# Down stage: row transfers issued one by one between the weight transfers of their queue

### Which function is being tuned?

```python
x = L0_attn_X
xn = _layernorm(x, axis=-1)
x = x + _L0_attn_ref(xn, ...) + _L0_ffn_ref(xn, ...)

def _L0_ffn_ref(hidden_state, gate_w, gate_scale, up_w, up_scale, down_w, down_scale):
    ...
    Wg = _dequant(gate_w, gate_scale)          # (w - 128) * scale
    Wu = _dequant(up_w, up_scale)
    Wd = _dequant(down_w, down_scale)
    g = jnp.einsum('bsh,ih->bsi', hidden_state, Wg)
    u = jnp.einsum('bsh,ih->bsi', hidden_state, Wu)
    h = jax.nn.silu(g) * u                     # 8192 wide
    return jnp.einsum('bsi,hi->bsh', h, Wd)    # 2048 wide
```

### Which lines change?

Rounds 1 to 7 of the row transfers: instead of all seven behind one weight transfer (m = 2, 18, 26, ... 58), the first two follow that weight and one more follows each of the next five weights. The order of the rows becomes 1, 2, 6, 7, 5, 3, 4, and each still waits for the same count of the product that frees its buffer. A wait for the first stores of `hops` is added ahead of round 1. Round 0 is left as it was.

```diff
 ORDER = (1, 2, 6, 5, 7, 3, 4)
+LATER = [(1, 2), (6,), (7,), (5,), (3,), (4,)]
...
             if m == 6:
                 e.wait_ge(self.s_hst, 16 * 32)
             self.load_dw(e, m)
+            part = m % 8 - 2
             if m == 2:
-                for k in ORDER:
+                e.wait_ge(self.s_hst, 16 * 8)
+            if m < 8:
+                for k in LATER[part]:
                     self.load_h(e, 1, k)
-            if m % 8 == 2 and m >= 18:
-                for k in ORDER:
-                    e.wait_ge(self.s_dp[k], m - 10)
+            elif m >= 18 and part >= 0:
+                for k in LATER[part]:
+                    e.wait_ge(self.s_dp[k], m - part - 10)
                     self.load_h(e, m // 8, k)
```

### Where does the old version spend its time?

The page is one execution under the profiler, slowest core; times in us unless marked ns, Lnnn a source line. Parts: engine busy times, 40 slices in busy tenths (PEclk is TensorE's granted clock), DMA queues, the critical chain, the costliest instruction groups (busy, mean ns, idle before and its releaser), DMA issues.

```text
span 2389.6 us, 37163 instructions; the slowest of 8 cores (2368.2 to 2389.6 us)
## 1 busy us (share of the span) xinstructions
PE 2185.6 (91%) x10984; PEld 1091.5 (46%) x10984; DVE 1506.1 (63%) x1802; ACT 1054.8 (44%) x1551; POOL 872.6 (37%) x704
## 2 busy tenths in 40 slices
PE   4458999999999999689999999999999969888889
PEld 2334565564656556234444444444444424333334
DVE  5441767777686776660566565656566559777776
ACT  4234656566665656531222222222222255555554
POOL 1232243414233320512233333333343335555555
PEclk9788999999999999899999999999999989999999
DMA  8442132222222200633333434343424363444333
GB/s 257 160 132 63 43 87 72 58 59 58 76 60 83 72 23 6 207 119 128 116 145 127 149 120 156 112 164 110 166 111 166 115 201 117 137 152 145 133 133 159
DMA packets 112527, 280.47 MB, mean 117 GB/s; under 512 B 10064, under 2 KB 47056, under 8 KB 101840
## 3 DMA queue, kind: packets, MB, share of 16 engines
q1 hardware_dynamic: 112336, 278.10, 35.4%
HBM read 232.45 MB, written 45.61 MB: 116 GB/s over the span
## 4 chain that ended last, share of the span: by engine, by line
PE 83%; DMA 6%; SPq 3%; DVE 3%; issue 3%; ACT 1%; POOL 1%; DVEq 0%; ACTq 0%; POOLq 0%
PE bank L771 32%; PE bank L807 13%; PE bank L551 13%; PE bank L546 9%; PE bank L604 4%; PE bank L641 4%; DMA dw<-dwq 3%; PE bank L706 2%; SPq L445 2%; DMA wof<-wop 1%; DVE bst L855 1%; PE bank L655 1%; PE bank L587 1%; DMA xns<-xnst 1%; ACT xn L1177 1%
## 5 line engine op out<-in xcount | busy, mean ns | idle before, releaser
L1247 ACT ACTIVATE ebig<-bank,biasc 128x512 bf16<-128x512 f32 x512 | 351.0, 688 | 295.1 <-PE bank L604 285.8
L807 PE MATMUL bank<-hb,dw 128*128 128x512 bf16 x1792 | 404.7, 390 | 64.7 <-ACT da L1353 61.1
L771 PE MATMUL bank<-xop,wsum 128*128 128x512 f16 x2048 | 447.2, 379 | 0.0
L551 PE MATMUL bank<-xn,wbf 128*128 128x512 bf16 x1536 | 386.8, 382 | 6.9 <-ACT xn L1177 6.9
L771 PE MATMUL bank<-xop,raw 128*128 128x512 f16 x1536 | 336.9, 379 | 0.0
L807 PEld LDWEIGHTS bank<-hb,dw 128*128 128x128 f16 x1792 | 178.3, 100 | 291.0 <-issue 91.5
L771 PEld LDWEIGHTS bank<-xop,wsum 128*128 128x128 f16 x2048 | 200.4, 98 | 241.6
L1465 POOL CAST wbf<-wf 128x512 bf16<-128x512 f32 x192 | 200.4, 1071 | 275.2 <-DMA wf<-wip 144.0
L546 PE MATMUL bank<-wbf,xn 128*128 128x256 bf16 x2048 | 259.3, 276 | 32.9 <-POOL wbf L1465 27.5
L546 PEld LDWEIGHTS bank<-wbf,xn 128*128 128x128 bf16 x2048 | 202.5, 99 | 100.3 <-issue 36.2
L1144 DVE SCALAR_TENSOR_TENSOR out_acc<-bank,dsc_sb,out_acc 128x512 f32<-128x512 f32 x256 | 178.1, 745 | 101.9 <-PE bank L807 97.6
(11 more groups left out here) (111 smaller groups left out, 2552.2 us busy)
## 6 DMA issues: line engine op xcount, KB each, us to landing
raw<-guq SPq DMA_DIRECT2D x64, 1024.0 KB, 7.5
wf<-wip SPq DMA_DIRECT2D x192, 256.0 KB, 4.1
dw<-dwq SPq DMA_DIRECT2D x64, 512.0 KB, 4.7
hops<-hop SPq DMA_DIRECT2D x32, 896.0 KB, 7.2
hb<-hops SPq DMA_DIRECT2D x56, 512.0 KB, 8.7
xt<-xb SPq DMA_DIRECT2D x16, 1024.0 KB, 9.9
wof<-wop SPq DMA_DIRECT2D x64, 256.0 KB, 3.7
xtt<-xtp SPq DMA_DIRECT2D x32, 256.0 KB, 7.4
```

The source lines that it names most:

```text
L551: m = e.matmul(self.pj[n % 2][:, :], self.wbf[0 if kind[0] == "Q" else 1][:, c * 256 + half:c * 256 + half + 128], self.xn2[t][:, c * 512: ...
L771: mm = e.matmul((two if k in (2, 7, 4) else one)[:, :], src[:, o + c * 128:o + c * 128 + 128], self.xop[XOP[k]][:, c * 512:c * 512 + 512], ...
L807: mm = e.matmul((two if k in (2, 7, 4) else one)[:, :], self.dw[m % 8][:, o + c * 128:o + c * 128 + 128], self.hb[r % 2][:, XOP[k] * 2048 ...
L1247: e.activation(self.ebig[:, kb * 512:kb * 512 + 512], self.psc[n % 2][:, :], AF.Exp, bias=self.biasc[g % 2][:, hh:hh + 1], scale=SCALE).th ...
```

### How fast was the old version?

| what | value |
|---|---|
| median of three runs | 2403.24 us |
| the profiled execution: its time, its span | 2391.13 us, 2389.6 us |
| TensorE busy, share of the span | 91% |
| VectorE / ScalarE / GpSimd busy | 63% / 44% / 37% |
| L807 (down products) busy; idle before them | 404.7 us; 64.7 us, of it 61.1 us for ACT da L1353 |
| L1341 (ScalarE centres a weight) busy; idle before it | 125.1 us; 68.0 us for DMA dw<-dwq |
| one weight transfer dw, median to landing | 4.7 us |
| one row transfer hb, median to landing | 8.7 us |

### Did it help?

Change in run time: -2.8%.

The kernel with the change takes 2334.1 us (median of four runs, 2332.89 to 2336.6), the one before 2399.47 us over its four runs. The ratio is 0.9723, 95% interval 0.969 to 0.9757: faster by 2.8%, some 65 us. In some executions of these kernels the cores of one die show a lower granted clock and the time is longer; such executions are left out of the times and ratios here.

What follows compares the result with a forecast made beforehand. TensorE was taken to bound the down stage except for seven eviction waits of 61.1 us; 41.6 plus about 10 us gave 51 us saved, with the clock's perhaps 5 us offset by remaining waits: 2351 us, range 2334 to 2374.

Steps and rivals of the forecast that it cites:

- The path: Down stage: weight queued behind seven rows lands late, ScalarE waits for it, its eviction is late, TensorE waits 61.1 us in all.
- the landing forecast for the change: Weight behind the rows, later rounds: with two rows ahead it lands five transfers, about 10 us, earlier, near 2025.5.
- The idle time: TensorE's waits for the eviction, down stage: nearly all of 41.6 us over six rounds and about 10 of 19.5 at the start.
- The clock: TensorE after a wait, down stage: clock stays lower for a while; without waits perhaps 5 us back, offset by remaining microsecond waits.
- The strongest way to no gain: Three later pairs per round: rows make the second weight some 3 us late in each, 54 us; time stays about 2405 us.
- The price of a row: Queue ahead of the late weight: 19.3 and 20.4 us for nine transfers, about 2 us for each beyond the first.

### Why was the prediction right in its direction and short in its size?

**The main cause.** In each of the six later rounds of the kernel before, seven row transfers stood in the one queue ahead of a weight that was wanted about 10 us later and landed 15.4 to 19.3 us after the issue of its pair's first weight. ScalarE, which works in a fixed order, waited for it with the evictions behind it, and TensorE waited 5.3 to 9.2 us for those, 41.6 us in all on the slowest core. With only two rows ahead of that weight it landed within 8.7 us in the pair read, and none of these waits is left on the slowest core. That it was this place in the queue, and not the burst of traffic, is shown by the kernel with the seven rows still together but one place later, behind the weight: it took 2340.5 us, against 2338.7 us with the rows of the later rounds alone spread and 2390.25 us for the kernel before in the same comparison. The full change took 2334.1 us.

**The path, right.** The prediction read the chain as weight behind seven rows, ScalarE's centring, eviction, TensorE, and took all of it for time of the critical path. On one core, the slowest before, the idle and busy time saved in the down products is 65.1 us and the span fell by 65.4 us. One reading of it was loose: ScalarE was said to begin its wait at 2026.36 us, which is when the late weight was issued. ScalarE ended the centring before it at 2024.87 us, 0.6 us ahead of the landing forecast for the change. That did no harm: in all twelve stalls read TensorE's stall was the landing, counted from the issue of the pair's first weight, less about 10.1 us, and the forecast had the landing at 9.3.

**The idle time, right.** It was put at 51 us (nearly all of 41.6 us, and about 10 of the 19.5 us at the start). On that same core the down products' idle time fell by 52.4 us: the later stalls by all of their 41.6, the one at the start from 19.5 to 7.4 us. Averaged over the eight cores, spreading the start alone took 8.7 us off the wait. The forecast was drawn from the core with the longest waits for the eviction, 61.1 us where the mean over the eight cores is 53.8; that mean fell by 44.5 us, to 9.3.

**The clock, the step that failed.** The prediction allowed "perhaps 5 us" for the clock that stands lower after a wait, and set it off in full against waits of a microsecond that might remain, so that the clock stood in the sum at nothing. On core 3 the busy time of the down products fell by 12.7 us, from 404.7 to 392.0 (13.4 from the slowest core before to the slowest after), and after the start of the stage TensorE's waits for the eviction came to 0.6 us at most on any core. The number had been readable before: 37.70 us at a granted clock of 0.94 hold 0.06 x 37.70 = 2.3 us of loss, and six such stalls make 13.6 us. Finer windows of the kernel before, over the first of these stalls (stretch, length, busy time by engine with TensorE first, granted clock, DMA share, GB/s), show how the loss is made:

```profile
2029.00:2038.20 9.20, 0.04 (x1) 0.01 (x1) 2.32 (x4) 2.70 (x3) 0.00 (x0) 0.70 0.85 311
2038.20:2040.00 1.80, 1.77 (x5) 0.68 (x6) 0.00 (x0) 0.46 (x1) 1.72 (x2) 0.50 0.02 5
2040.00:2042.00 2.00, 2.00 (x6) 0.62 (x5) 0.00 (x0) 0.74 (x2) 1.63 (x2) 0.50 0.00 0
2042.00:2044.00 2.00, 2.00 (x9) 0.83 (x8) 0.57 (x1) 0.64 (x1) 1.55 (x2) 0.78 0.00 0
2044.00:2046.00 2.00, 2.00 (x11) 0.94 (x10) 1.79 (x5) 0.69 (x2) 0.11 (x1) 1.00 0.00 0
```

The clock is 0.70 in the stall, 0.50 in the first 3.8 us after it and 1.00 from 6 us after it on. The two levels are 1.2 and 2.4 GHz, so a mean of 0.94 was no steady state but about 4.5 us of half clock. Runs of 164 matmuls behind a long stall took 37.1 to 38.1 us in the kernel before, 37.66 in the mean, and 35.57 us in other kernels of this case where the clock stayed up: 2.1 us for each stall.

The Trainium skill, "TensorE: Matmul & The Clock Gate", in the part on the HAM clock gate, says that the gate knows only these two rates and goes to the lower one when the engine has been idle, and to the higher after it has been busy. The trace agrees: the fine windows read 0.50 and 1.00, with mixed ones between.

So on core 3 it was 52.4 + 12.7 = 65.1 us against the 51 us forecast. The range was placed too high, in part for the same reason: its low end, 2334, left the measured 2334.1 us only just inside.

**A second part of the 17 us was the starting point, not the mechanism.** The saving was taken off 2403.24 us, the median of three runs, while the execution whose rows were read had taken 2391.13 us. Seven later runs of the same kernel had a median of 2390.25 us. From profiled execution to profiled execution the time fell by 58.2 us, from 2391.13 to 2332.89. That is 6 us more than the 52 taken off; the other 11 us are the 12.1 us by which the median stood above its profiled execution before, less 1.2 us of the same kind after.

**The strongest way to no gain did not happen.** It had the second weight 3 us late in each of three pairs a round. The later pairs carry 2 MB each, and the second weight was there in time: on the slowest core ScalarE has no wait for a weight after the start of the stage. On the other cores it has 0.3 to 5.2 us of such waits in all, none longer than 2.1 us, and they reach TensorE as 0.6 us at most.

**The price of a row was not one number.** The prediction divided one landing of 19.3 us by its nine transfers and took 2 us each. In a kernel with four rows ahead of the weight instead of seven (ratio 0.9855), three rows fewer took 5.6 us off the first of the six stalls, 3.3 off the second and about 4 us off the last four, 1.4 us for a row. That did not hurt the forecast of the full change, which had slack, but it did hurt that of this middle case: stalls of 1.6 to 4.9 us where 0 to 3.2 were expected.

The Trainium skill, "DMA: Bandwidth & Descriptors", in "Queues, rings and completion order", says that each DMA engine takes the descriptors of a ring in their order. This case's trace agrees as far as it can show it: in the kernel before, the weight behind the rows landed at 2035.42 us, 9.06 us after its own issue where the median is 4.7, and the last of the seven rows, issued at 2023.97 us, landed 10.2 us later, ahead of it.

**What stays open.** The kernel with the start alone spread measured 0.9994 (0.9963 to 1.0025), although its trace has 8.7 us less waiting. Its span averaged over the cores was some 5 us shorter; whether the rest reaches the end isn't settled. Nor was anything tried on the wait at the start that remains, 10.6 us on the slowest core.

### What carries over to other kernels?

On a queue that serves several consumers, look for the transfer with the earliest deadline and count what stands ahead of it; moving it ahead of a block, or the block behind it, can bring nearly as much as spreading the block (here 49.8 us against 51.5). If an engine works in a fixed order, a late input of a side task holds up the main path: here the stall was the landing less 10.0 to 10.1 us in all twelve cases read. Price a stall of TensorE by its length and by the matmuls behind it, and read the granted clock in windows of a few us, since a mean of 0.94 over 38 us can be a full clock with 4.5 us at half. And take a forecast saving off the time of the execution whose rows were read as well as off the median: here the two differed by 12.1 us.

### What did the runs show of the hardware that I had not expected?

- Each long stall of TensorE cost about 2.1 us more than its length: 12.7 us of busy time over six on core 3. The stalls of 5.3 us and more were each followed by 4.5 us at a granted clock of 0.50 to 0.65. Of the shorter ones, those of 1.6, 2.5 and 3.6 us left it at 1.00 behind them, that of 4.9 us was followed by 4.5 us at 0.70 and one of 2.0 us by 4.5 us at 0.62, so length alone doesn't decide.
- A long block of rows also went with a slow issue. In the kernel before, SyncE spent 9.68 us to issue seven rows, and the weight behind them was issued only at 2026.36 us; in the changed kernel two rows took 0.93 us. So 10.2 of the 19.3 us until that weight landed had passed before it was issued, against 1.45 of at most 8.7 us after the change: most of what the weight gained, it gained in the issue.
- The cores differ by where they stand before the down stage: core 7 began it at 1908.8 us in the profiled run before and at 1922.7 us in the one after, with the same code ahead of it. Its span fell by 36.9 us only, while its down products saved 50.6 us. A comparison of stages is safer on one core and from the start of the stage.
